# Groups of 14 steps, one scan per group in the plain passes, every row fetched

**Trace summary.** One profiled execution on the slowest core, in us unless ns is written; L12 is line 12 of the kernel. 1 busy time (PEld: TensorE's weight loads), 2 busy tenths in 40 slices (PEclk: granted clock), 3 DMA queues, 4 the chain that ended last, 5 costly groups with the idle time before them and its releaser, 6 DMA issues.

```text
span 7046.8 us, 60994 instructions
## 1 busy us (share of the span) xinstructions
PE 2933.7 (42%) x16877; PEld 1719.9 (24%) x16877; DVE 4860.9 (69%) x9330; ACT 2516.3 (36%) x6099; POOL 5104.1 (72%) x5264
## 2 busy tenths in 40 slices
PE   4677758988500000010000010000015999779897
PEld 2444435555300000000000000000003555445554
DVE  7676756676688888778888878888876444444444
ACT  3444422222255555445555535555542000000000
POOL 6777767777577777667777757777764777777776
PEclk9888879999755555555555555555557999979998
DMA  4444436666455554454555535555533666546664
GB/s 141 158 158 159 158 119 201 205 201 202 131 161 161 161 160 158 140 163 158 161 161 161 161 120 160 159 160 161 161 125 107 211 207 206 184 156 209 207 212 156
DMA packets 448552, 1169.62 MB, mean 166 GB/s; under 512 B 109489, under 2 KB 142271, under 8 KB 448200
## 3 DMA queue, kind: packets, MB, share of 16 engines
q1 hardware_dynamic: 239852, 655.38, 25.8%
q0 software_dynamic: 208352, 510.28, 25.4%
HBM read 691.61 MB, written 473.62 MB: 165 GB/s over the span
## 4 chain that ended last, share of the span: by engine, by line
POOL 57%; issue 24%; DVE 8%; DMA 7%; PE 3%; ACT 1%; SPq 0%; POOLq 0%; DVEq 0%
POOL arena L1856 57%; DMA arena<-table,near_idx 6%; DVE outs L737 2%; PE banks_ps L1538 1%; DVE work L755 1%; DVE arena L765 1%; PE banks_ps L1497 1%; PE cin_ps L1538 0%; DVE bn_st L557 0%; DVE work L807 0%; DVE bias L812 0%; DVE hot_both L791 0%; PE banks_ps L1474 0%; DVE work L872 0%; ACT near_idx L1250 0%
## 5 line engine op out<-in xcount | busy, mean ns | idle before, releaser
L1856 POOL DMA_INDIRECT arena<-table,near_idx x4894 | 4758.2, 972 | 1608.9 <-issue 1456.5
L1509 PE MATMUL cin_ps<-ident,tails 128*128 128x128 f32 x9 | 2.7, 439 | 3215.4 <-DVE tails L997 3215.4
L1538 PE MATMUL banks_ps<-arena,work 128*128 128x384 bf16 x6750 | 1176.2, 333 | 198.9 <-DMA work<-kept_hots 197.6
L737 DVE SCALAR_TENSOR_TENSOR outs<-outs,fence,arena 128x128 f32<-128x128 f32 x1568 | 555.0, 354 | 880.2 <-DMA arena<-table,near_idx 834.8
L737 DVE SCALAR_TENSOR_TENSOR outs<-outs,same,arena 128x128 f32<-128x128 f32 x1568 | 545.8, 348 | 531.7 <-DMA arena<-table,near_idx 515.4
L1538 PEld LDWEIGHTS banks_ps<-arena,work 128*128 128x128 fp8e4 (+1 forms) x6750 | 658.1, 100 | 685.6 <-DMA work<-kept_hots 165.7
L1250 ACT COPY near_idx<-src_i 128x7 int32<-128x7 int32 x784 | 150.9, 194 | 1842.6 <-DVE outs L737 1838.0
L1509 PEld LDWEIGHTS cin_ps<-ident,tails 128*128 128x128 f32 x9 | 1.5, 212 | 3217.7 <-DVE tails L997 3217.7
L872 DVE TENSOR_TENSOR_SCAN work<-work,banks_ps 128x1024 f32<-128x1024 f32 x336 | 768.1, 2286 | 11.5
L832 DVE TENSOR_TENSOR pair_ps<-pair_ps,arena 128x896 f32<-128x896 f32 x336 | 369.5, 1100 | 410.5 <-DMA arena<-table,near_idx 410.4
L1303 ACT COPY outs<-work 128x896 f32<-128x896 f32 x336 | 602.0, 1792 | 5.3 <-DVE work L872 5.3
(11 more groups left out here) (245 smaller groups left out, 5063.4 us busy)
## 6 DMA issues: line engine op xcount, KB each, us to landing
rows_plain<-outs SPq DMA_DIRECT2D x448, 448.0 KB, 3.0
work<-kept_hots SPq DMA_DIRECT2D x432, 400.0 KB, 5.0
rows_att<-outs SPq DMA_DIRECT2D x336, 504.0 KB, 3.0
arena<-table,near_idx POOLq DMA_INDIRECT x4894
kept_hots<-hot_small SPq DMA_DIRECT2D x162, 400.0 KB
table<-arena SPq DMA_DIRECT2D x18, 512.0 KB, 3.0
qtable<-arena SPq DMA_DIRECT2D x33, 256.0 KB, 3.8
table<-H SPq DMA_DIRECT2D x24, 256.0 KB, 2.0
```

The source lines that it names most:

```text
L737: v.scalar_tensor_tensor(out_plain[:, s, j, :], prev, flags[:, bass.ds(first + j, 1)], row, *ops).then_inc(s_agg, 1)
L1538: ins = pe.matmul(pick_bank[u], hot[:, t, :], parts3[:, :, t, :], start=(t == 0), stop=(t == NB - 1))
L1856: pool.indirect_dma_start(dst, None, tab, bass.IndirectOffsetOnAxis(ap=idx, axis=0))\
```

**Timings so far.**

| What | Value |
|---|---|
| Time, median of 3 runs | 7046.83 us (7046.72 to 7049.4) |
| Time of the profiled execution | 7048.55 us |
| Span of its profile | 7046.8 us |
| GpSimd (POOL) busy | 5104.1 us (72%), 5264 instructions |
| VectorE (DVE) busy | 4860.9 us (69%), 9330 instructions |
| TensorE (PE) busy | 2933.7 us (42%), 16877 instructions |
| ScalarE (ACT) busy | 2516.3 us (36%), 6099 instructions |
| Chain that ended last | POOL 57%, issue 24%, DVE 8%, DMA 7%, PE 3%, ACT 1% |
| DMA queues, share of 16 engines | hardware 25.8%, software (indirect) 25.4% |

**Computes.**

```python
# passes 0, 1 (SAGE, twice): sum of source rows per target
agg = segment_sum(h[src], dst); agg = agg / max(deg, 1); h = relu(agg @ Wl + b + h @ Wr)
# passes 2, 3, 4 (attention, 8 heads of 16; pass 4 adds edge_bias[edge_type])
alpha = sum(q[dst] * k[src], -1) * SCALE            # per edge and head
a = exp(alpha - segment_max(alpha, dst)[dst])
out = segment_sum(v[src] * a, dst) / segment_sum(a, dst)
# passes 5, 6 (GIN, twice): maximum of source rows per target
agg = segment_max(h[src], dst); h = (h + agg) @ W + b
```

**Patch.** A group has 14 steps instead of 7, a pass 56 groups instead of 112; the ring has 3 slots instead of 4, and two slots hold rows to be stored. No row is picked: one-hots, table parts, their stores and loads are gone. GpSimd takes its indices from `src_i` and `dst_i` themselves; the staged copies stay only for a branch for far-apart targets. In a plain pass ACT lays the 14 landed rows feature-first into PSUM (`msg`, each feature with a column for the carry and 14 steps) and spreads the group's flags over the features; VectorE runs one scan over the 128x1920 values; ACT lays the scan's sums back as rows. The node degrees are counted two steps to a matmul. Attention does the same operations on groups of twice the size.

```diff
-GROUP = 7
-RING = 4
-LOOPS = 28
-PER_WINDOW = 2
-SPAN = PER_WINDOW * GROUP
+GROUP = 14
+GROUPS = 56
+RING = 3
+OUT = 2
+SPAN = GROUP
...
-PICKS = {0: [1, 1, 1, 1], 1: [2, 1, 2, 1], 5: [2, 1, 2, 1], 6: [2, 1, 2, 1]}
-KEPT = 6
...
+            def plain_group(k, g):
                 ops = (ALU.mult, ALU.add) if KINDS[k] == SUM else (ALU.add, ALU.max)
-                for j in range(GROUP):
...
-                    v.scalar_tensor_tensor(out_plain[:, s, j, :], prev, flags[:, bass.ds(first + j, 1)],
-                                           row, *ops).then_inc(s_agg, 1)
...
+                v.wait_ge(s_spread, scanned(k, g))
+                v.tensor_tensor_scan(sums_plain, decay_plain, msg, 0.0, *ops).then_inc(s_agg, 1)
...
             # ACT, plain passes
+                for g in range(GROUPS + 1):
+                    if g:
+                        act.wait_ge(s_agg, scanned(k, g - 1))
+                        act.wait_ge(s_store[(g - 1) % OUT], stored(k, g - 1))
+                        act.copy(out_plain[:, (g - 1) % OUT, :, :], by_edge(sums_plain)).then_inc(s_rows, 1)
+                    if g < GROUPS:
+                        act.copy(decay_plain.rearrange("p (f t) -> p f t", t=GROUP + 1),
+                                 flags[:, g, :].unsqueeze(1).to_broadcast([P, D, GROUP + 1]))
+                        act.wait_ge(s_land[g % RING], landed(k, g))
+                        act.copy(by_edge(msg), ring_plain[:, g % RING, :, :])
+                        act.copy(column(msg, 0), column(sums_plain, GROUP) if g else zero_bf[:, 0:D])                            .then_inc(s_spread, 1)
...
             # GpSimd, plain passes
-                    for s in range(RING):
-                        staged(k, 0, s)
-                        rows_of_group(k, s)
-                    for it in range(1, LOOPS):
-                        for s in range(RING):
-                            staged(k, it, s)
-                            rows_of_group(k, s, GROUP - picks(k, s))
+                    for g in range(GROUPS):
+                        if g >= RING:
+                            pool.wait_ge(s_spread, scanned(k, g - RING))
+                        for j in range(GROUP):
+                            fetch(ring_plain[:, g % RING, j, :], table[k], src_i[:, g * GROUP + j:g * GROUP + j + 1],
+                                  s_land[g % RING])
...
             # GpSimd, attention passes
+                    for g in range(GROUPS):
+                        s, first = g % RING, g * GROUP
+                        if g >= RING:
+                            pool.wait_ge(s_att, after_b(k, g - RING, 2))
+                        fetch(window[:, s, :], qtable[k], dst_i[:, first:first + 1], s_window[s])
+                        for j in range(GROUP):
+                            fetch(ring[:, s, j, :], table[k], src_i[:, first + j:first + j + 1], s_land[s])
```

More of the change, by code:

```diff
@@ L201, in gnn_kernel @@
         dst_i = sb("dst_i", [P, STEPS], I32)
-        same = sb("same", [P, STEPS])
-        fence = sb("fence", [P, STEPS])
+        flags = sb("flags", [P, GROUPS, GROUP + 1])
         bias = sb("bias", [P, STEPS, HEADS])
@@ L343, in gnn_kernel @@
         next_q = pair_ps[:, GD:GS]
[L344 to L349, removed]
+        LA = [weights[:, b, :, :] for b in range(2)]
         s_x = [sem(f"x_loaded{b}") for b in range(NBLK)]
@@ L371, in gnn_kernel @@
         s_land = [sem(f"rows_landed{s}") for s in range(RING)]
-        s_window = [sem(f"windows_landed{s}") for s in range(WINDOWS)]
+        s_window = [sem(f"windows_landed{s}") for s in range(RING)]
         s_query = sem("edge_queries_landed")
@@ L382, in gnn_kernel @@
         s_far = sem("far_windows_summed")
[L383 to L391, removed]
         s_on = sem("carried_on")
-        s_store = [sem(f"rows_stored{s}") for s in range(RING)]
-        s_agg = sem("agg_steps")
+        s_store = [sem(f"rows_stored{o}") for o in range(OUT)]
+        s_agg = sem("agg_groups")
+        s_spread = sem("rows_spread")
         s_att = sem("att_steps")
@@ L412, in gnn_kernel @@
         s_out = sem("output_stored")
[L415 to L453, removed]
+        def uses(s, g=GROUPS):
+            return len(range(s, g, RING))
+        def landed(k, g):
+            return 16 * GROUP * (k * uses(g % RING) + uses(g % RING, g) + 1)
@@ L454, in gnn_kernel, with window_landed, stored, scanned @@
+        def window_landed(k, g):
+            return 16 * (att_number(k) * uses(g % RING) + uses(g % RING, g) + 1)
+        def stored(k, g):
+            return 16 * (k * (GROUPS // OUT) + g // OUT)
+        def scanned(k, g):
+            return sum(KINDS[j] != ATT for j in range(k)) * GROUPS + g + 1
+        def per_att(k, each):
+            return sum(each(j) for j in range(k) if KINDS[j] == ATT) * GROUPS
         A_STEPS = {k: 6 + (k == 4) for k in range(PASSES)}
         B_STEPS = 3
-        a = t = w = x = 0
@@ L471, in store_base @@
-        def store_base(k):
-            return 16 * LOOPS * k
+        att_base = {k: per_att(k, lambda j: A_STEPS[j] + B_STEPS) for k in range(PASSES)}
+        weigh_base = {k: per_att(k, lambda j: 3) for k in range(PASSES)}
+        rows_base = {k: per_att(k, lambda j: 2) + scanned(k, -1) for k in range(PASSES)}
+        far_base = {k: per_att(k, lambda j: 2) for k in range(PASSES)}
         def after_a(k, g, i):
@@ L676, in _ @@
             step(v.tensor_copy(dstf, dst_i[:, :]), "ordered")
-            step(v.memset(out_plain[:, RING - 1, GROUP - 1, :], 0.0))
+            step(v.memset(out_plain[:, OUT - 1, GROUP - 1, :], 0.0))
             step(v.memset(window, 0.0))
             step(v.memset(zero_bf[:, :], 0.0))
-            step(v.memset(same[:, 0:1], 0.0))
-            step(v.tensor_tensor(same[:, 1:STEPS], dstf[:, 1:STEPS], dstf[:, 0:STEPS - 1], ALU.is_equal))
-            step(v.tensor_scalar(fence[:, :], same[:, :], -1.0, -NEG, ALU.add, ALU.mult))
+            step(v.memset(equal[:, 0:1], 0.0))
+            step(v.tensor_tensor(equal[:, 1:STEPS], dstf[:, 1:STEPS], dstf[:, 0:STEPS - 1], ALU.is_equal))
+            step(v.memset(flags[:, :, 0], 0.0))
+            step(v.tensor_copy(flags[:, :, 1:GROUP + 1], equal.rearrange("p (g j) -> p g j", j=GROUP)), "flags")
             step(v.tensor_copy(small[:, 0:1], before[:, :]))
@@ L714, in _ @@
             step(v.tensor_copy(iota_ps, lo_iota[:, :]))
-            def plain_group(k, it, s):
-                g = it * RING + s
-                ahead_it, ahead_s = two_on(it, s)
-                ahead = made(k, ahead_s) and ahead_it not in (0, LOOPS)
-                picked = units(k, s) if not (isinstance(it, int) and it == 0) else []
-                v.wait_ge(s_land[s], landed(k, it, s))
-                ready(s_store[s], it * 16 + store_base(k))
-                first = it * (RING * GROUP) + s * GROUP
-                flags = same if KINDS[k] == SUM else fence
-                ops = (ALU.mult, ALU.add) if KINDS[k] == SUM else (ALU.add, ALU.max)
-                for j in range(GROUP):
-                    if picked and j == GROUP - 1 - len(picked):
-                        whole_rows(k, it, s)
-                    prev = out_plain[:, s, j - 1, :] if j else out_plain[:, (s - 1) % RING, GROUP - 1, :]
-                    ready(s_agg, first + (agg_base[k] + j))
-                    row = ring_plain[:, s, j, :]
-                    for i, (u, step_of) in enumerate(picked):
-                        if j == step_of:
-                            v.wait_ge(s_whole, pick_number(k, it, s) + (i + 1))
-                    v.scalar_tensor_tensor(out_plain[:, s, j, :], prev, flags[:, bass.ds(first + j, 1)],
-                                           row, *ops).then_inc(s_agg, 1)
-                    if k == 0 and j < 2:
-                        hots(it, s, j)
-                    if k == 1 and j < 3:
-                        edge_bias(it, s, j)
-                    if ahead and j < PIECES:
-                        one_hot(k, ahead_it, ahead_s, j)
@@ L783, in hots @@
-            def hots(it, s, part):
-                b = s % 2
-                first = it * (RING * GROUP) + s * GROUP
+            def plain_group(k, g):
+                ops = (ALU.mult, ALU.add) if KINDS[k] == SUM else (ALU.add, ALU.max)
+                v.wait_ge(s_spread, scanned(k, g))
+                v.tensor_tensor_scan(sums_plain, decay_plain, msg, 0.0, *ops).then_inc(s_agg, 1)
+                if k == 0:
+                    hots(g, 0)
+                    hots(g, 1)
+                if k == 1:
+                    for part in range(3):
+                        edge_bias(g, part)
@@ L787, in hots @@
+            def hots(g, part):
+                b = g % 2
+                first = g * GROUP
                 if part == 0:
-                    ready(s_hist, it * RING + s)
+                    ready(s_hist, g)
                 hot, width = ((hot_lo, LO), (hot_hi, HI))[part]
                 v.tensor_tensor(hot[:, b, :, :],
```

(184 more changed lines are left out.)

396 lines of the change are left out of this document (92 added, 304 removed).

**Forecast.** The prediction took GpSimd's indirect fetches, one every 1.25 us, to bound the kernel. It summed 7047 + 743 (added fetches) + 55 (pass ends) − 45 (one-hots gone) to 7800 us, range 7715 to 7890.

**Outcome.** Run time went up by 12.1%.

The kernel takes 7903.0 us after the change (median of 8 runs, 7901.73 to 7906.69), against 7048.4 us for the kernel before in the same runs: 1.1212 times as long, 95% interval 1.12 to 1.1224, or 855 us slower. The profiled execution took 7904.96 us, its span is 7902.5 us.

What follows compares the result with a forecast made beforehand.

Steps and rivals of the forecast that it cites:

- GpSimd's queue bounds the kernel, and the change lengthens it: GpSimd's queue, plain passes: 594 fetches added at 1.25 us each, 743 us in all.
- The new chain of ACT and VectorE hides behind the fetches: Plain passes: the chain takes about 14 us per 14 steps, under 17.5 us for 14 fetches, so it hides.
- About 45 us come back in the plain passes: Pass 0: without one-hots, fetches that took 1.03 us busy instead of 0.96 give back perhaps 45 us.
- The attention passes keep their length: Attention passes: they keep one window fetch per 14 steps; the sum has no term for them.
- The last group of a pass takes longer to finish, 55 us in all: End of each of seven passes: the last group finishes about 8 us later, +55 us.
- The rival, that the 0.30 us between fetches go when indices are read in place: GpSimd's issue before each fetch: 0.30 us goes with staged index columns, giving about 5990 us; chance of faster 0.03.

**Why the prediction was right in its direction and too low.**

- **GpSimd's queue bounds the kernel, and the change lengthens it: right, and the main cause.** The change gives GpSimd 594 more indirect fetches (5488 instead of 4894), because rows that TensorE picked are now fetched. With the picked rows taken away alone, the kernel before took 7696.6 us instead of 7046.8, so 650 of the 855 us come from that, with what one-hots no longer hold already taken off. An undisturbed fetch comes every 1.25 us, as was predicted.
- **The new chain of ACT and VectorE hides behind the fetches: right.** It was put at 14 us for 14 steps, and its parts sum to 11.3 us, against 17.5 us of fetching.
- **About 45 us come back in the plain passes, since one-hots no longer disturb the fetches: right in kind, too small.** 594 fetches at 1.25 us are 743 us, the plain passes grew by 610, so 133 us came back. In all four plain passes of the kernel before, fetches had been held, that is, lasted longer than an undisturbed one of 0.944 us, by 132 us in sum. By the operation whose end they followed, 51 us belong to one-hot comparisons in pass 0, 23 to those in pass 1, 36 to taking the node table apart, 20 to the single steps of VectorE and 2 to others. The prediction put a price on pass 0 alone, for which its 45 us were near, and read it from a stretch that reaches into pass 1. After the change the plain passes hold 1 us.
- **The attention passes keep their length: wrong, and the step that failed.** The prediction counted their fetches, found them unchanged (840 in each pass), and gave the body of these passes no term. They grew by 176 us. The larger groups had pushed the attention weights out of PSUM into SBUF, so that VectorE's product of values and weights read both operands from SBUF, and the larger group made that product 2.03 us long. A fetch that started inside it was held beyond its end: 162 fetches in 168 groups, by 1.08 us on average, which is 175 us. With the weights copied back into PSUM ahead of the product the kernel took 7739.5 us instead of 7903.0, though the product still lasted 2.03 us; with the weights left in SBUF and the product cut into four instructions it took 7783.6 us. The diff shows the operand's move, and the longer fetches of pass 0 were in the rows, put down to the one-hots and not to where their operands lay; how much a product of 2.03 us would hold, no row of before shows. In the kernel before, the same move of the weights cost some 7 us in one run (7054.1 against 7046.8), since its product lasted 1.10 us and fell between two starts of fetches in two of the three passes.
- **The last group of a pass takes longer to finish, 55 us in all: right in kind, 70 us measured.** The idle time of GpSimd from the last fetch of pass 6 to the next was 7.83 us before, and is 15.27 us now, since a whole spread of rows, scan and laying out follow the last row. The stretches behind attention passes grew by 10 to 15 us each, where 8 had been allowed. Over the seven passes that idle time behind the last fetch grew by 64 of the 70 us. That these are the drain is read from the traces; no run took it alone.
- **The rival, that the 0.30 us between fetches go when indices are read in place: wrong, as was held likely.** The gap is 0.30 us after the change too.

The sum as measured: 743 for the added fetches, less 133 that came back in the plain passes, plus 176 in the attention passes, plus 70 between the passes, makes 856 us against 753 predicted. Two errors partly cancelled: with only the attention passes left out and the rest as measured, the forecast would have been 176 us too low and not 103.

The end of the last pass, timeline of GpSimd after the change:

```profile
7838.13 0.94 POOL L1609 DMA_INDIRECT arena<-table,src_i  x1 [0.30 <-issue]
7854.34 0.94 POOL L1609 DMA_INDIRECT head<-rows_plain,head_i  x1 [15.27 <-DMA rows_plain<-outs]
```

The same place in the kernel before:

```profile
6989.59 0.94 POOL L1856 DMA_INDIRECT arena<-table,near_idx  x1 [0.30 <-issue]
6998.37 0.94 POOL L1856 DMA_INDIRECT head<-rows_plain,head_i  x1 [7.83 <-DMA rows_plain<-outs]
```

On the held fetches the Trainium skill, page "SBUF — State Buffer", section "Who interferes with whom", says that a VectorE instruction with two SBUF inputs contends with a GpSimd instruction that reads SBUF, and that one with at most one SBUF input, outside the modes that use two ports, does not. By that rule a fetch that takes its indices from SBUF waits beside this product; the trace agrees: 162 fetches that began inside it were held with the weights in SBUF, and none of 238 with the weights in PSUM.

**What to carry to other kernels.**

Where one engine's queue bounds a kernel, count its instructions before anything else: work that looks wasteful on an idle engine (here TensorE at 42%) may be what spares the engine that is full. When a larger tile pushes an operand from PSUM into SBUF, look who runs beside the instruction that reads it: here a VectorE product with both inputs in SBUF held the GpSimd fetch beside it. At 1.10 us, shorter than the 1.25 us from one fetch to the next, it fell between two starts in two passes of three and cost some 7 us in the whole kernel, which was a matter of phase; at 2.03 us it held a fetch by 1.08 us in nearly every group. Cutting it into four instructions saved 119 us, and moving one operand to PSUM 163 us.

**What the runs showed of the hardware that was not expected.**

- An indirect fetch of 0.94 us that started at least 0.2 us inside VectorE's product of values and weights, both in SBUF, ended 0.80 to 0.82 us after the product ended, in every case seen: 162 in the kernel after, 114 in the kernel before with its weights in SBUF.
- What decides lies within a few ns of the start. In the kernel with the product in four instructions 32 fetches began up to 0.044 us behind the start of one, and took 0.95 us; the seven that began 0.045 to 0.049 us behind it took 1.46 or 1.47 us.
- Cutting 2.03 us of product into four instructions lengthens it to 2.63 us and saves 119 us in the whole, because GpSimd gets in between them.
- Two instructions in a row can hold one fetch: in the kernel before one began inside a subtraction of 3.49 us and ended only 0.12 us behind the cast that followed, 4.39 us long. The same was seen for eight fetches, two in each plain pass; so a fetch does not always get through at the end of the instruction in which it began.
